# Seven unread matrix products added between TensorE's steps in the second block's last stage

**Trace summary.** One profiled execution on the slowest core, in us unless ns is written; L12 is line 12 of the kernel. 1 busy time (PEld: TensorE's weight loads), 2 busy tenths in 40 slices (PEclk: granted clock), 3 DMA queues, 4 the chain that ended last, 5 costly groups with the idle time before them and its releaser, 6 DMA issues.

```text
span 311.3 us, 5636 instructions; the slowest of 8 cores (307.1 to 311.3 us)
## 1 busy us (share of the span) xinstructions
PE 262.2 (84%) x1745; PEld 215.2 (69%) x1745; DVE 200.5 (64%) x437; ACT 124.9 (40%) x266; POOL 56.7 (18%) x66
## 2 busy tenths in 40 slices
PE   5988679898899999998984997658964897899994
PEld 5844345657688978997972997318953786678893
DVE  1429669896774534658378689999577987502431
ACT  2001323434664565676045830335222342314743
POOL 4103332314021131114220000300001022102122
PEclk9999989999999999999999899956997799958999
DMA  6999910000000002100000000000000000000000
GB/s 162 303 340 313 332 66 2 2 2 2 2 1 2 0 3 40 26 0 0 2 1 1 2 0 2 0 1 0 2 0 1 0 0 4 0 0 19 0 1 20
DMA packets 7242, 12.89 MB, mean 41 GB/s; under 512 B 4023, under 2 KB 6173, under 8 KB 6445
## 3 DMA queue, kind: packets, MB, share of 16 engines
q1 hardware_dynamic: 7213, 12.53, 13.3%
HBM read 12.02 MB, written 0.51 MB: 40 GB/s over the span
## 4 chain that ended last, share of the span: by engine, by line
PE 50%; DVE 25%; issue 14%; ACT 5%; POOL 2%; DVEq 1%; DMA 1%; ACTq 0%; POOLq 0%
PE ps L1131 8%; PE ps L957 7%; PE ps L941 6%; PE ps L942 6%; DVE shared L548 3%; PE ps L258 3%; DVE shared L473 3%; DVE shared L467 3%; PE ps L218 2%; PE ps L1143 2%; PE ps L1069 2%; ACT shared L1314 2%; PE ps L975 1%; PE ps L326 1%; PE ps L1060 1%
## 5 line engine op out<-in xcount | busy, mean ns | idle before, releaser
L1661 DVE TENSOR_TENSOR p_hid<-p_sil,ps 128x256 f32<-128x256 f32 x68 | 27.9, 417 | 33.9 <-ACT p_sil L1314 33.1
L1314 ACT ACTIVATE p_sil<-ps 128x256 f32<-128x256 f32 x68 | 25.4, 384 | 38.5 <-PE ps L942 34.5
L1131 PE MATMUL ps<-shared,w_w 128*128 128x128 f32 x128 | 28.8, 398 | 7.6 <-DVE shared L1905 4.2
L1131 PEld LDWEIGHTS ps<-shared,w_w 128*128 128x128 f32 x128 | 26.6, 231 | 11.2 <-issue 10.1
L258 PE MATMUL ps<-shared 128*128 128x512 f32 x48 | 26.4, 685 | 2.1 <-ACT shared L399 1.3
L957 PEld LDWEIGHTS ps<-w_w,p_hid 128*128 128x128 f32 x144 | 21.0, 191 | 4.9 <-issue 3.3
L1314 ACT ACTIVATE p_scaled<-ps,p_cw 128x128 f32<-128x128 f32 x68 | 21.1, 366 | 6.7 <-PE ps L957 2.4
L957 PE MATMUL ps<-w_w,p_hid 128*128 128x128 f32 x144 | 21.9, 277 | 1.4 <-DVE p_hid L1661 1.4
L1314 ACT ACTIVATE shared<-ps 128x256 f32<-128x256 f32 (+4 forms) x28 | 12.3, 479 | 25.7 <-PE ps L975 9.1
L957 PEld LDWEIGHTS ps<-w_w_dn,p_hid 128*128 128x128 f32 x128 | 19.0, 195 | 4.8 <-issue 3.4
L941 PE MATMUL ps<-p_yT,w_w 128*128 128x256 f32 x72 | 21.9, 385 | 0.0
(11 more groups left out here) (234 smaller groups left out, 495.3 us busy)
## 6 DMA issues: line engine op xcount, KB each, us to landing
w_w<-w SPq DMA_DIRECT2D x1, 2304.0 KB
w_w_up<-w_up SPq DMA_DIRECT2D x1, 2048.0 KB
shared<-w_qkv SPq DMA_DIRECT2D x1, 1536.0 KB, 8.6
late<-early_rows SPq DMA_DIRECT2D x1, 1183.0 KB, 11.3
w_w<-w SPq DMA_DIRECT2D x1, 1152.0 KB
w_w_dn<-w_dn SPq DMA_DIRECT2D x1, 1024.0 KB
shared<-w_out SPq DMA_DIRECT2D x1, 512.0 KB, 10.5
w_own_heads<-own_heads SPq DMA_DIRECT2D x1, 256.0 KB
```

The costliest lines, as they stand in the source:

```text
L1131: last = nc.tensor.matmul(state[:, h, :], blocks[:, n, first + h].rearrange("p b n -> p (b n)"), U_[:, n, :, first + h], start=True, stop= ...
L1314: return nc.scalar.activation(out_, in_, func, **kw)
L1661: tt(hid[:, u % RING, :], sil[:, u % RING, :], UP_BANK[u % RING][:, CH:2 * CH], ALU.mult).then_inc(mul, 1)
```

**Old kernel.**

| what | value |
|---|---|
| time, median of 3 runs | 314.18 us (313.12 to 327.41) |
| time of the profiled execution | 312.83 us |
| its span, slowest core (core 0) | 311.3 us |
| spans of cores 0 to 7 | 311.3, 307.1, 311.2, 307.8, 307.6, 307.3, 307.1, 308.9 us |
| TensorE busy, core 0 | 262.2 us, 84% |
| granted TensorE clock from 272.2 to 281.7 us, cores 0 to 7 | 0.54, 0.85, 0.60, 1.00, 1.00, 0.86, 0.87, 0.82 |
| the same from 265.0 to 272.2 us, cores 0 to 7 | 1.00, 0.95, 1.00, 1.00, 1.00, 0.95, 0.94, 1.00 |

**Computes.**

```python
gate = jax.nn.sigmoid(x @ gate_w1 @ gate_w2).reshape(b, n, h, dh)
og = o * gate
og = og * jax.lax.rsqrt(jnp.mean(og * og, axis=-1, keepdims=True) + NORM_EPS)
out = og.reshape(b, n, d) * norm_weight
return out @ Wo
...
param = jnp.einsum('bik,kj->bij', U, V)
weight = param[:, :-1, :]
bias = param[:, -1, :]
out = jnp.einsum('bsd,bde->bse', x, weight)
out = out + bias[:, None, :]
...
x = x + _L1_attn_ref(...)
x = x + _L1_ffn_ref(_L1_cond2_ref(x, ...), ...)
```

**Patch.** A helper `keep_clock(count)` issues `count` matrix products (64 x 256 result, contraction over 128 rows) from the identity and the down weights `w_dn`, into the upper half of PSUM bank 6, where nothing reads them. It first waits for the last state copy of chunk 0, which lies far back. It is called with 3 ahead of `s_ogT(1)`, 1 ahead of `s_x3T(1)`, 2 ahead of `s_t(1)` and 1 ahead of `s_z(1)`.

```diff
+        def keep_clock(count):
+
+            pe.wait_ge(*m_act[0].done(f"kept{PIECES[0] - 1}"))
+            for _ in range(count):
+                nc.tensor.matmul(ps[C:P, 6, CH:2 * CH], ident[:, 0:C], w_dn[:, 0, :, :].rearrange("p i d -> p (i d)")[:, 0:CH],
+                                 start=True, stop=True)
...
             units.to(51)
             s_early(1)
+            keep_clock(3)
             s_ogT(1)
+            keep_clock(1)
             s_x3T(1)
+            keep_clock(2)
             s_t(1)
+            keep_clock(1)
             s_z(1)
             units.to(52)
             s_znT(1)
```

**Predicted.** TensorE was taken to set the end, with core 0 slowest through its clock: 3.45 us regained less 1.1 us for late products gives 2.3 us back, span 309.0, plus 1.5 us makes 310.5 us, range 308.2 to 314.0.

**Effect.** Run time went down by 0.76%.

| | before | after |
|---|---|---|
| time, median | 314.18 us | 311.03 us |
| ratio of the times | | 0.9924, 95% interval 0.9896 to 0.9952 |
| span of the slowest core in the profiled execution | 311.3 us | 309.4 us |
| spans of cores 0 to 7 | given ahead | 309.3, 309.0, 309.2, 307.4, 309.4, 306.7, 309.2, 309.4 us |
| granted clock, 272.2 to 281.7 us, cores 0 to 7 | 0.54, 0.85, 0.60, 1.00, 1.00, 0.86, 0.87, 0.82 | 1.00 on all eight |

The kernel became 0.76% faster. (The ratio leaves disturbed executions out, which the medians contain: the undisturbed times of before in this comparison are 313.12, 313.19 and 314.18 us, those of after 310.88 to 311.58.)

The account below looks back on a forecast made before the run.

Parts of the forecast that it names:

- what bounds the stretch: From chunk 1's transpose to the next one: TensorE works in order and sets the end, so gains there mostly reach the last store.
- core 0's loss was the clock: Transpose to next transpose: 10.81 us on core 0 at clock 0.54 against 7.36 on core 3, 3.45 us lost.
- the pauses bring the clock down: TensorE idles 1.42 and 0.73 us before core 0's clock falls; with them nearly gone the clock should stay up.
- the first four: Three products fill 1.29 of the 1.42 us pause, one fills 0.43 of the 0.73: next to no cost.
- the cost of the three late products: Ahead of generated weights, 0.86 us meeting 0.18 us idle; last product, 0.43 us, meeting none: 1.1 us added on every core.
- The other side: Clock falls all the same on one core; its three late products cost 0.86 us each, about 2.2 us more: 315 us.
- the expected span of 309.0: Core 0's whole run: 3.45 us regained less 1.1 us added gives 2.3 us back from 311.3, nearly the slowest span.
- Time less span: Whole kernel: measured time exceeds the slowest span by 1.5 us, as in the profiled execution.

**Why the prediction was nearly right, and where it was off.**

**The main cause, shown.** TensorE waits 1.4 us for VectorE ahead of chunk 1's transpose, and on most cores its clock falls from 2.4 to 1.2 GHz soon after (six of eight in the trace of before). Work in that pause keeps the clock up. With only the three products ahead of the transpose the kernel took 309.5 us, ratio 0.9878 to before, with 1.00 granted on all eight cores and 7.35 to 7.37 us from the transpose to the next one, where the worst core of before needed 10.81. With those three and the fourth taken out and the late three kept, seven of eight cores lost the clock and the ratio was 1.0002. With all seven made 8 columns wide, six lost it and the ratio was 1.0022. Taken together, the clock stayed at 1.00 here on 24 of 24 traced cores with that pause filled, and on 5 of 24 with it open or filled by narrow products only.

**What the gain is made of.** Core 0, the slowest of before, needed 10.81 us from the transpose to the next one; after the change every core needs 8.69 to 8.75 us: the clock gives back 3.45 us and the three late products take about 1.34. From the second transpose to the end of the slowest core it is 28.2 us before and after, so all of it reaches the end. The slowest span fell by 1.9 us (311.3 to 309.4), a little less than the 2.11 us between the two stretches, as the slowest core reached the transpose 0.26 us later, and the time fell by 0.76%.

**Right: what bounds the stretch, and that core 0's loss was the clock.** The prediction compared core 0, at half clock, with core 3, at full clock, read that 3.45 us was lost there and that it was the whole difference of their spans. With the clock up and no late products, every core needs the 7.35 to 7.40 us that core 3 needed before.

**Right, but not shown by its own rows: that the pauses bring the clock down.** The prediction named the pauses of 1.42 and 0.73 us "that came before the fall". Core 3 had the same two pauses and kept its clock, so the comparison showed what the fall cost, not what caused it. That filling the pauses would hold the clock was a guess, which the runs bore out. It was also wider than needed: with the second pause left open the clock still stayed at 1.00 on all cores, so filling the first alone is enough. On core 0 the clock fell at about 272.9 us (in steps of 0.2 us it is 1.00 up to 272.8 and 0.50 from 273.0), some 0.2 us into the second pause. Filling only the second pause was not run.

**Right: the first four are nearly free.** Those are the three products ahead of the transpose and the one ahead of the product by `wo1`. From the last product ahead of them to the transpose it is 2.03 us on core 0 before and after, and from the transpose to the product by `wo1` 1.14 to 1.19 us after and 1.14 to 1.15 before.

**Mis-sized: the cost of the three late products, "0.68 + 0.43 = 1.1 us is added on every core".** The first term was for the two products ahead of the generated weights, 0.86 us less 0.18 us of idle time, the second for the one ahead of the product by `vmat`. Together they measured 1.34 us (8.70 against 7.36). The prediction counted 0.43 us a product, the spacing of equal products in a row; standing between steps of other shapes, the two cost 1.01 us together and the last 0.57, from one start to the next. The idle they could use was about as foreseen: 0.76 us of the pair's 1.01 was added. This missing 0.24 us, and 0.26 us by which the slowest core came later to the transpose (272.52 us against 272.26), take the expected span of 309.0 to about the measured 309.4. The 0.26 us is not the added products' doing: the last product ahead of them already starts that much later (270.49 us against 270.23). Time less span was 1.6 us and not 1.5, which gives 311.03 where 310.5 was forecast.

**The other side did not come.** The clock falling in spite of the products would have given 315 us; it was 1.00 on all eight cores in the traced execution, and the times behind the ratio are 310.88 to 311.58 us. The prediction gave this side 2.2 us for three products at 0.86 us each; those make 2.6 us, and what was taken off is not said. No run here has all seven products at full width and a fall.

**What the change leaves on the table.** Its three late products are not needed to hold the clock. They take back 1.34 us of what the first three bring: 309.50 us without them and without the fourth, against 311.03. Those two numbers come from different comparisons, whose intervals just touch (0.9855 to 0.9902 and 0.9896 to 0.9952); the traces show the difference directly, 7.36 against 8.70 us.

**What to carry to other kernels.**

Look at the granted clock of each core beside the spans: where equal code takes 7.4 us on one core and 10.8 on another, what the engine did just before the fall suggests where to act. It takes a run to show it, since cores with the same pauses can keep the clock. Work put into a wait of TensorE that is there anyway cost nothing here (2.03 us to the transpose with and without it) and kept the clock for the steps behind it. The same work put where the next step is nearly ready cost nearly its full length (0.76 of 1.01 us, and 0.56 of 0.57), so place it by the idle time in the trace and test each group alone. The slowest of eight cores sets the time, so a loss that strikes some cores in each run can be nearly the loss of all: filling the pause took 3.6 us off the time (309.5 against 313.1 us), where one core of before lost 3.45.

**What was not expected of the hardware.**

Half clock followed a pause of 1.4 us, with one of 0.73 us behind it, on six of eight cores of the kernel before, and it followed pauses of 0.94 to 0.98 us, with 0.52 to 0.55 us behind, on six of eight cores with narrow products. Yet the same pause does not always do it: cores 3 and 4 of the kernel before idled 1.42 and 1.39 us and stayed at 1.00. Nor is the length of the pause enough to tell: some 10 us earlier TensorE waits even longer for VectorE (1.75 us, up to 262.25 us on core 0 of before), nothing fills that wait in any of the six kernels, and the step behind it took 3.69 us on 46 of 48 traced cores. On one of the other two (core 1 of the kernel with narrow products) it took 5.63 us, with 0.50 granted from 264 us on. No run here shows what decides. The Trainium skill, page "TensorE: Matmul & The Clock Gate", section "Part 1: The HAM clock gate (the "warmup" mystery)", says that the full clock is released by activity, which is judged over a window that runs freely and does not start anew with the kernel. That the same pause struck some cores and not others, and others in other runs, agrees; the window itself is in no trace here. The page "Perfetto Trace Analysis" of the Trainium skill, section "Matmul Optimizations", says to run matmuls back to back in batches, since the engine scales its power by utilisation. The ratio of 0.9878 for three products without use agrees.

The falls also have two lengths, about 3.4 us and about 10 us, and the long ones set the end: 10.81 and 10.10 us for the stretch on the two cores of before that had them, 8.54 to 8.64 on the four with short ones (on core 2 the half clock went on for some 2 us past the second transpose). With the three late products alone all seven falls were short, with narrow products five of six were long. One traced execution of each is too little to call that a rule.
